# Products of constants between the routing steps of an attention and expert layer

### What does this kernel compute?

```python
x = x + attn(layernorm(x), Wq, Wk, Wv, Wo)   # x: (4, 1024, 128), 16 heads of 8, softmax over 1024 keys, ctx @ Wo.T
x = x + ffn(layernorm(x))

def ffn(x):                                  # 8 experts, H 128, F 512
    scores = einsum('bsh,he->bse', x, wr) + br
    expert_id = argmax(scores, axis=-1)
    h = gelu(einsum('bsh,ehf->ebsf', x, w1) + b1)
    y = einsum('ebsf,efh->ebsh', h, w2) + b2
    return y of each row's own expert
```

### What does the change do?

The transposes of the context and of the normalised rows now share one PSUM bank, each waiting for the ScalarE copy that last emptied it. The freed bank takes products of two constant tiles (bfloat16, 128 x 128 weights and 256 columns), which nothing reads: 34 for each half, 8 before the last count and 100 after it.

```diff
         a_ps = ps("a_ps", [P, HALF])
+        warm_ps = ps("warm_ps", [P, HALF])
         o_ps = ps("o3_ps", [P, BT, D])
-        n_ps = ps("n_ps", [P, HALF])
+        n_ps = a_ps
...
             def transpose_context(b, h):
                 k = 2 * b + h
                 pe.wait_ge(mixed_ready, k + 1)
+                if not (isinstance(b, int) and k == 0):
+
+                    pe.wait_ge(xn_copied, k)
...
             def transpose_rows(b, h):
                 k = 2 * b + h
+                pe.wait_ge(mixed_copied, k + 1)
...
+            warm = before_sb[:].rearrange("p a q -> p (a q)")
+
+            def keep_warm(n):
+
+                for _ in range(n):
+                    nc.tensor.matmul(warm_ps[:, 0:2 * P], before_sb[:, 1, :], warm, start=True, stop=True)
+
             def block_of(this, before, after):
 
                 transpose_rows(*before)
+                keep_warm(6)
                 score_rows(*before)
                 transpose_context(*this)
+                keep_warm(4)
                 rank_rows(*before)
                 times_wo(*this)
                 if after:
                     turn_heads(*after)
+                keep_warm(24)
...
             rank_rows(B - 1, 1)
+            keep_warm(8)
             pe.wait_ge(slot_ready, NB)
             nc.tensor.matmul(count_ps, before_sb[:, 1, :], taken_bf[:], start=True, stop=True).then_inc(count_ready, 1)
+            keep_warm(100)
```

### Where does the old version spend its time?

The page is one execution under the profiler, slowest core; times in us unless marked ns, Lnnn a source line. Parts: engine busy times, 40 slices in busy tenths (PEclk is TensorE's granted clock), DMA queues, the critical chain, the costliest instruction groups (busy, mean ns, idle before and its releaser), DMA issues. The chain is left out here.

```text
span 1014.1 us, 19752 instructions
## 1 busy us (share of the span) xinstructions
PE 889.8 (88%) x5265; PEld 304.7 (30%) x5266; DVE 773.2 (76%) x1134; ACT 635.8 (63%) x1212; POOL 153.3 (15%) x274
## 2 busy tenths in 40 slices
PE   4634799999999999999999999999998687629896
PEld 2310112222222222222222222222211576519875
DVE  6929779999999999999989999899960367635543
ACT  2230278888888888888888888888888211104332
POOL 4550000000000000000000000000000034314444
PEclk9775589999999999999999999999999666559999
DMA  4456131423414324143241332413331644136663
GB/s 114 177 156 192 49 106 31 120 75 86 123 51 112 85 74 129 50 106 90 69 137 49 100 96 64 137 51 98 105 91 73 204 128 138 46 108 198 185 181 99
DMA packets 61137, 108.61 MB, mean 107 GB/s; under 512 B 20026, under 2 KB 35773, under 8 KB 54992
## 3 DMA queue, kind: packets, MB, share of 16 engines
q1 hardware_dynamic: 57712, 101.37, 34.9%
q0 software_dynamic: 2816, 6.32, 1.7%
q10 hardware_dynamic: 576, 0.53, 0.2%
HBM read 82.86 MB, written 25.84 MB: 107 GB/s over the span
## 5 line engine op out<-in xcount | busy, mean ns | idle before, releaser
L540 DVE TENSOR_REDUCE neg_max<-m_ps 128x1 f32<-128x1024 f32 x512 | 601.5, 1218 | 66.0 <-PE m_ps L602 64.7
L576 ACT ACTIVATE probs<-s_ps 128x512 f32<-128x512 f32 x1024 | 554.0, 598 | 143.5 <-PE s_ps L621 138.6
L621 PE MATMUL s_ps<-exp_q,exp_k 75*128 75x512 bf16 x1024 | 313.8, 389 | 3.6 <-ACT probs L576 3.6
L632 PE MATMUL o_ps<-probs,v_sb 128*9 128x512 f32 x2048 | 271.0, 601 | 0.9 <-ACT probs L576 0.7
L602 PE MATMUL m_ps<-max_k,max_q 56*128 56x512 bf16 x1024 | 172.3, 401 | 30.6 <-DVE neg_max L540 16.4
L621 PEld LDWEIGHTS s_ps<-exp_q,exp_k 75*128 75x128 bf16 x1024 | 60.4, 97 | 295.2 <-ACT probs L576 289.7
L515 POOL TENSOR_TENSOR neg_pieces<-neg_t,zero_row 128x32 bf16<-128x32 f32 x32 | 8.0, 250 | 638.3 <-DVE neg_t L546 638.3
L602 PEld LDWEIGHTS m_ps<-max_k,max_q 56*128 56x128 bf16 x1024 | 48.6, 93 | 182.0 <-issue 115.3
L1167 DVE TENSOR_TENSOR pre<-h_ps,b_sb 128x512 f32<-128x512 f32 x40 | 27.6, 691 | 49.6 <-PE h_ps L1216 48.9
L632 PEld LDWEIGHTS o_ps<-probs,v_sb 128*9 128x9 f32 x2048 | 30.5, 88 | 107.6 <-ACT probs L576 88.8
L1216 PE MATMUL h_ps<-x_t,up 128*128 128x128 f32 x320 | 46.3, 290 | 7.8 <-DMA up<-w 7.0
(11 more groups left out here) (114 smaller groups left out, 442.8 us busy)
## 6 DMA issues: line engine op xcount, KB each, us to landing
max_q<-q_parts SPq DMA_DIRECT2D x68, 192.0 KB
max_k<-k_parts SPq DMA_DIRECT2D x68, 192.0 KB
up<-w SPq DMA_DIRECT2D x40, 256.0 KB, 2.8
exp_q<-q_parts SPq DMA_DIRECT2D x48, 192.0 KB
exp_k<-k_parts SPq DMA_DIRECT2D x48, 192.0 KB
ctx_raw<-ctx_sb SPq DMA_DIRECT2D x32, 256.0 KB, 2.0
raw<-ctx_raw SPq DMA_DIRECT2D x8, 1024.0 KB, 5.8
row_in<-sorted_rows SPq DMA_DIRECT2D x40, 128.5 KB, 2.5
```

Source lines behind the costliest of these rows:

```text
L540: nc.vector.tensor_reduce(neg_max[:, hf, col:col + 1], m_ps[u % 2][:], mybir.AxisListType.XY, ALU.max, negate=True).then_inc(m_free, 1)
L576: nc.scalar.activation(probs[t % 2][:, j, :], s_ps[s_bank(par, n)][:], ACT.Exp, scale=QK_SCALE).then_inc(exp_done, 1)
L621: nc.tensor.matmul(s_ps[s_bank(par, n)][:], exp_k[par][0:SCORE_ROWS, j, kc * P:(kc + 1) * P], exp_q[par][0:SCORE_ROWS, j, hf * HALF:(hf + ...
L632: last = nc.tensor.matmul(o_ps[j * QUAD:j * QUAD + VW, :], v_sb[par][:, kc, j, :], probs[t % 2][:, j, :], start=(kc == 0), stop=(kc == TIL ...
```

### How fast was the old version?

| | before |
|---|---|
| median of 3 runs | 1014.37 us (1011.82 to 1016.59) |
| profiled execution | 1016.58 us, span 1014.1 us |
| TensorE matmul busy, whole span | 889.8 us (88%) |
| VectorE busy, whole span | 773.2 us (76%) |
| mean granted TensorE clock | 0.907 |
| granted clock, 840 to 850 us (route) | 0.66 |
| granted clock, 890 to 900 us (end of route) | 0.50 |
| granted clock, 920 to 960 us (experts) | 1.00 |
| TensorE busy in 840 to 850 us | 7.98 us |
| VectorE busy in 840 to 850 us | 6.87 us |

### Faster or slower?

The kernel now needs 0.78% less time.

| | before | after |
|---|---|---|
| median (8 runs each) | 1012.73 us (1010.59 to 1017.12) | 1004.91 us (1002.59 to 1006.42) |
| ratio, 95% interval | | 0.9922 (0.9905 to 0.9939) |
| profiled execution, span | 1016.58 us, 1014.1 us | 1002.59 us, 1000.8 us |
| first head transpose to the gate of the expert stage | 111.2 us | 103.8 us |
| from that gate to the end | 109.9 us | 109.8 us |

The kernel is 7.8 us faster. The two spans differ by 13.3 us, but 5.9 of these lie ahead of the first head transpose, where the change does nothing; executions of one kernel differ by that much, as the spread of the medians' runs shows.

A forecast was written before the change was run, and what follows sets the result against it. Bound by a TensorE-VectorE loop over eight half batches, TensorE at clock 0.5 to 0.67. Seven halves give 10 us, last scores 0.8, warmer experts 1, first fillers cost 1.5: about 11 us less, 1003.5 us, range 997 to 1011.

The forecast's parts named there:

- the clock would rise and stay: Route stage, TensorE: with its gaps filled, the granted clock rises from 0.5 to 0.67 and stays, as in the dense expert stage.
- the new waits of the shared bank would cost nothing: Shared PSUM bank: each new wait is for a copy that TensorE has already waited for, so it costs nothing.
- six and four fillers fit into the waits for the copy and for the choice: Each half: at an estimated 0.12 us a filler, six and four about fit into TensorE's waits for copy and choice.
- the score and output products lie on the loop's path and give back 0.8 and 1.0 us: Each half: score products (1.77 us) and output products (2.08 us) give back about 0.8 and 1.0 us at full clock.
- the 24 fillers in each half overrun the wait for the rows by 0.7 us: Before the row transposes: head transposes 2.2 us, fillers 2.9, against 4.35 us; overrun 0.7, some 0.3 won back.
- seven halves give 1.4 us each, 10 us: Loop of half batches: 7 halves at 1.4 us gained each, 10 us in sum.
- the last score products give 0.8 us more: Last score products, counted beside the seven halves: a gain of 0.8 us.
- the first fillers at the half level cost 1.5 us: First block: its fillers still run at half clock and cost 1.5 us.
- the last hundred fillers fit into TensorE's wait for the expert stage: Before the first expert transpose: the hundred need some 12 us and fit into TensorE's 15.63 us.
- they bring the experts 1 us: Expert stage: a warmer start brings 1 us.
- The way to the other side: Short gaps keep the clock low, each half grows some 4 us, the hundred delay the experts: near 1045 us; slower 0.12.

### Why was the prediction right, and where its terms were off?

**That the clock would rise and stay: right, and it is the main cause of the outcome.** The prediction said that fillers in TensorE's gaps would bring the granted clock of the route stage from 0.5 to 0.67 to the full level of 2.4 GHz. Between 800 and 870 us it went from 0.65 to 0.98, and the kernel from 1012.73 to 1004.91 us (ratio 0.9922, 0.9905 to 0.9939). With the shared bank and no fillers the clock stayed at 0.68 and the kernel took 1012.26 us, ratio 0.9997: all of the gain is the fillers'. They won it by the clock: in the seven halves from the first residual to the last, VectorE's way from the scores to the residual, with the output products in it, fell by 6.1 us in all, and its waits for the score products by 3.1. It was enough that TensorE had work: float32 transposes of the identity in place of the products gave 0.98 and 1005.33 us.

**That the new waits of the shared bank would cost nothing: right**, by the same run without fillers (0.9982 to 1.0012). **That six and four fillers fit into the waits for the copy and for the choice: right** at the full level. In the halves read the score products began 0.06 us behind the end of the copy, as before, and TensorE still waited 0.48 us behind the four.

**That the score and output products lie on the loop's path and give back 0.8 and 1.0 us: nearly right for a half that had run at the half level.** There VectorE's wait for the scores went from 1.67 to 0.96 us, 0.7 less, and from the start of the scores' addition to the residual it went from 3.92 us to between 2.81 and 2.90, 1.0 to 1.1 less. Not every half before was so slow: the halves took 10.5 to 11.7 us, since the clock was at the full level for part of some (score products of 1.06 us in two of them).

**That the 24 fillers in each half overrun the wait for the rows by 0.7 us: wrong.** A filler took 0.116 us, as estimated, but 16 head transposes took 1.91 us and not 2.2, and in most halves the rows came later than assumed. There TensorE still waited about 0.5 us behind the fillers. In the two halves of the loop with 24 fillers where the rows came early, 3.6 and 3.7 us behind the residual and not 4.2, it did not wait, and by the times at which its transposes began they overran by 0.2 us or less.

**That seven halves give 1.4 us each, 10 us: too much; they gave 7.5.** This is the term that was mis-sized. The forecast took 0.8 us for the scores and 1.0 for the outputs in each half, less 0.4 for the overrun: 5.6 and 7.0 less 2.8. Measured were 3.1 and 6.1, no overrun, and a norm that cost 1.65 us. The scores are the largest miss: before the change, two of the seven halves already had their score products at the full level and two more in part, so there was less to win. The norm is a cost that the prediction did not have: in five of the eight halves after the change, two short VectorE operations of the norm took 0.39 to 0.40 us and not 0.17, and the path from residual to first normalised row grew from 3.67 to 4.17 us. VectorE got to the norm about 1 us earlier against GpSimd's row of indirect sends, which scatter the rows into the sorted table (one every 1.27 us), and now met the ends of two of them. Before, one half of the seven had such an operation of 0.39 us, and in most of the others only a copy met the end of a send, off the path. Holding the sends 0.9 us longer brought the operations back to 0.17 and 0.24 us in four halves, and these from 10.3 to 9.9 us. The third is a fall of the clock to the half level for some microseconds between 820 and 830 us (0.83 in that stretch), with output products of 2.05 us; that half took 11.2 us and not 10.3, which is what the outputs lack. What set it off is open: the waits ahead of it were as long as in the other halves.

**That the last score products give 0.8 us more: wrong, 0.** They took 1.44 us against 1.88, so the clock had fallen for a part of them; TensorE had idled 2.19 us ahead of the rows' transposes and 0.68 behind. VectorE's wait for them shrank by 0.6 us, the longer norm took back 0.5, and what lies behind the scores took 0.25 us longer: from the last residual to the expert stage it is 23.66 us against 23.51.

**That the first fillers at the half level cost 1.5 us: wrong, 0.** By the time of the first fillers the clock had risen: the first six took 0.82 us, the time of the full level, and the first half with fillers took 9.5 us against 10.5.

**That the last hundred fillers fit into TensorE's wait for the expert stage: right; that they bring the experts 1 us: wrong.** They took 12.3 us of that wait and cost nothing. But TensorE idled 3.06 us behind them and 1.35 us again, and the expert stage's first two groups of products took 2.04 and 2.08 us as before. The expert stage took 109.8 us against 109.9. Without the hundred and the eight ahead of them the kernel took 1004.89 us, against 1004.91.

**The way to the other side, that the short gaps still left keep the clock low and the kernel ends near 1045 us, did not come about.** With the 24 fillers alone in each half the clock was 0.83 and the ratio to the kernel before 0.9965 (0.9946 to 0.9984); with the 6 and 4 alone it was 0.81 and 0.9972 (0.9957 to 0.9987). So with the waits of 0.7 to 0.9 us left open, or the one of 1.6 to 2.8 us, the clock did fall in part and by the medians more than half of the gain was lost, but the kernel was still faster than before and not slower.

The terms forecast came to 10 to 11 us; 7.8 were measured. The range held the time, and part of how near it came is luck: an overrun that was not there made up for some of what the scores, the norm and the fall of the clock took away. And the forecast of 1003.5 us started from a median of 1014.37 us over three runs, where eight runs gave 1012.73, so the time was missed by 1.4 us and the gain by 3.

### What carries over to other kernels?

Where TensorE waits on a loop with other engines, read the granted clock of that stretch and what its products take at either level: if some on the path run at half speed, work in all of its waits, the waits of 0.7 us as well as the long one, can be worth more than it costs, as long as each filler group ends about when its wait does, reckoned at the full clock (0.116 us each here). A run with the scaffolding alone and runs with one group of fillers each tell which of them work; here 108 of the 346 did nothing. And when a loop gets shorter, look again at whatever runs beside it with a period of its own: short operations off and on the path change places in meeting it.

### What had not been expected of the hardware

- A float32 transpose of 128 columns as a filler held the clock as well as a bfloat16 product of 256 columns: 24 of either took 2.78 us, and the clock was 0.98 with both.
- With the 24 fillers alone, a wait of 0.91 or 0.92 us was followed in four of six halves by output products at the half level (2.05 or 2.06 us in place of 1.14), though the transposes just ahead of it had run at the full level. In one such half TensorE had also waited 0.35 us for the rows and 0.68 us for the copy ahead of that. That the clock falls behind waits as short as these was not expected; which of them sets it off is open.
- VectorE's `tensor_scalar` on 128 x 4 elements, and its copy of that size, took 0.38 to 0.40 us and not 0.17 where they met the last 0.4 us of a GpSimd indirect send, and ended within 0.04 us of it. All 63 such cases in the norms of the eight kernels' traces had begun 0.41 to 0.44 us before the send's end; those that began 0.50 us or more before it ran in at most 0.24. A `tensor_tensor` with two inputs in SBUF stayed at 0.16 to 0.17 us, also in the five cases where it began 0.36 to 0.45 us before a send's end. The Trainium skill's page "SBUF — State Buffer", section "Who interferes with whom", says that copies and `tensor_scalar` in a two-port mode share a port pair with GpSimd and that one of the two blocks the other, while `tensor_tensor` has no such mode but contends with GpSimd's reads when both its inputs are in SBUF. The traces agree with the page on copies and `tensor_scalar`, and show no contention of `tensor_tensor`. They differ in that only the last part of a send of 0.96 us blocked an operation, not the whole of it.
